# First attention, norms, stored rows and router logits in one batch loop, with a joint query and key weight

### What does this kernel compute?

```python
h = L0_tok(x); h = concatenate([h, txt], axis=1)
h = h + L0_attn(layernorm(h))          # changed
h = h + L0_ffn(layernorm(h))           # its norm, stored rows and router logits changed
...
def L0_attn(x, Wq, Wk, Wv):            # one head, width 192
    q, k, v = x @ Wq.T, x @ Wk.T, x @ Wv.T
    attn = softmax(q @ k.T) / sqrt(192)
    return attn @ v
def L0_ffn(x, router_w, Wg, Wu, Wd):   # 8 experts, the best 2 for each token
    logits = x @ router_w.T
...
```

### What does the change do?

The steps `norm_stats` "n0", `attention0`, `norm_stats` "n1" and the call of `norm_and_score` for "f0" become one new `attention0`, which `moe` calls in the place of `norm_and_score` (for "f1" it still calls that). It does:

- Before the loop TensorE turns Wq and Wk and multiplies them, so that scores are x (Wq^T Wk) x^T: one product with the joint weight (`queries`) takes the place of Q and of K.
- The loop over batches is written out (no hardware loop), one batch at a time, with the steps of several batches interleaved on each engine: in round n TensorE does router products of batch n-3, joint product and V of n, turn of the probabilities of n-1, turn of the rows of n+1, scores of n, turn of the normed rows of n-2, weighing of n-1.
- VectorE takes the statistics of each batch in the loop (`spread_of`), once for the attention's norm and once, behind the addition, for the next norm; GpSimd makes the reciprocal root by a power of -0.5 (`root_of`). Consecutive dependent VectorE operations wait on a semaphore (`link`).
- The normed rows are stored by SyncE in the loop, from four buffers (`rows2`).
- ScalarE makes all copies out of PSUM but the logits. `z`, `prob`, `probT` and `rows` have one buffer each, `xT` and `v` two; each product has a PSUM bank of its own.

```diff
-def attention0(k, WqT, WkT, WvT):
...
-def moe(k, name, E, routerT, w_in1, w_in2, w_down, b1, b2, after):
+def moe(k, name, E, score, w_in1, w_in2, w_down, b1, b2, after):
...
-        norm_and_score(k, name, routerT, logits, E, keep=b2 is not None, normed=normed)
+        score(logits, normed)
...
+def attention0(k, WqT, WkT, WvT, routerT, logits, normed, E):
+    nc, h, stats = k.nc, k.h, k.stats
+    KEPT = 4
+    with ExitStack() as ctx:
...
+        @block.sync
+        def _(sp):
+            for w, src in ((wq, WqT), (wk, WkT), (wv, WvT), (router, routerT)):
+                sp.dma_start(w[:], halves(src)).then_inc(S["w_in"], 16)
+            for b in range(B):
+                to = normed[b * N:(b + 1) * N].rearrange("(t p) d -> p t d", p=H2)
+                sp.wait_ge(S["rows2"], b + 1)
+                sp.dma_start(to[:, :, 0:D], rows2[b % KEPT][:]).then_inc(kept[b % KEPT], 16)
+                sp.dma_start(to[:, :, D:WIDE], rows2[b % KEPT][:, :, 128:D]).then_inc(kept[b % KEPT], 16)
+            for u in range(KEPT):
+                sp.wait_ge(kept[u], 32 * (B // KEPT))
+        @block.gpsimd
+        def _(pool):
+            def root_of(r, n):
+                pool.wait_ge(S[f"var{r}"], n + 1)
+                nc.gpsimd.tensor_tensor(root[r][:], var[r][:], half[:], ALU.pow).then_inc(S[f"root{r}"], 1)
+            nc.gpsimd.memset(half[:], -0.5).then_inc(S["half"], 1)
+            pool.wait_ge(S["half"], 1)
+            root_of(0, 0)
+            root_of(0, 1)
+            for n in range(B + 2):
+                if n >= 2:
+                    root_of(1, n - 2)
+                if n + 2 < B:
+                    root_of(0, n + 2)
+        @block.tensor
+        def _(pe):
+            def join_weights():
+                pe.wait_ge(S["w_in"], 64)
+                turn(pe, k, z_bank[0:H2], wq).then_inc(S["w_turned"], 1)
+                turn(pe, k, v_bank[0:H2], wk).then_inc(S["w_turned"], 1)
+                pe.wait_ge(S["w_kept"], 2)
+                for e in range(2):
+                    for d in range(2):
+                        last = pe.matmul(view(s_bank)[:, e, :], wq_rows[:, d, e * H2:e * H2 + H2], wk_rows[:, d, :],
+                                         start=(d == 0), stop=(d == 1))
+                last.then_inc(S["w_made"], 1)
+            def turn_in(n):
+                pe.wait_ge(S["rows"], n + 1)
+                pe.wait_ge(S["xT"], n)
+                turn(pe, k, t_bank[0:H2], rows).then_inc(S["turned"], 1)
+            def queries(n):
+                pe.wait_ge(S["xT"], n + 1)
+                pe.wait_ge(S["z"], n)
+                for e in range(2):
+                    for d in range(2):
+                        last = pe.matmul(view(z_bank)[:, e, :], both_w[:, d, e * H2:e * H2 + H2], xT[n % 2][:, d, :],
+                                         start=(d == 0), stop=(d == 1))
+                last.then_inc(S["y"], 1)
+            def values(n):
+                pe.wait_ge(S["v"], n)
+                times_turned(pe, view(v_bank), xT[n % 2], wv).then_inc(S["v_in"], 1)
+            def turn_probs(n):
+                pe.wait_ge(S["prob"], n + 1)
+                pe.wait_ge(S["probT"], n)
+                turn(pe, k, p_bank[0:H2], prob).then_inc(S["prob_turned"], 1)
+            def scores(n):
+                pe.wait_ge(S["z"], n + 1)
+                times_turned(pe, view(s_bank), z, xT[n % 2]).then_inc(S["scores"], 1)
+            def weigh(n):
+                pe.wait_ge(S["probT"], n + 1)
+                pe.wait_ge(S["v"], n + 1)
+                pe.wait_ge(S["added"], n)
+                times_turned(pe, view(o_bank), probT, v[n % 2]).then_inc(S["out"], 1)
+            def turn_normed(n):
+                pe.wait_ge(S["rows2"], n + 1)
+                pe.wait_ge(S["x2T"], n)
+                turn(pe, k, t2_bank[0:H2], rows2[n % KEPT]).then_inc(S["turned2"], 1)
+            def route_scores(n):
+                pe.wait_ge(S["x2T"], n + 1)
+                pe.wait_ge(S["logged"], n)
+                times_turned(pe, l_view(), x2T, router).then_inc(S["scored"], 1)
+            join_weights()
+            turn_in(0)
+            pe.wait_ge(S["w_kept"], 3)
+            for n in range(B + 3):
+                if n >= 3:
+                    route_scores(n - 3)
+                if n < B:
+                    queries(n)
+                    values(n)
+                if 1 <= n <= B:
+                    turn_probs(n - 1)
+                if n + 1 < B:
+                    turn_in(n + 1)
+                if n < B:
+                    scores(n)
+                if 2 <= n < B + 2:
+                    turn_normed(n - 2)
+                if 1 <= n <= B:
+                    weigh(n - 1)
+        @block.scalar
+        def _(act):
...
+            nc.scalar.activation(warm[:], k.ident[0:H2, 0:1], ACT.Exp)
+            keep(wq_rows, z_bank, "w_turned", 1, "w_kept")
+            keep(wk_rows, v_bank, "w_turned", 2, "w_kept")
+            keep(xT[0], t_bank, "turned", 1, "xT")
+            keep(both_w, s_bank, "w_made", 1, "w_kept")
+            for n in range(B + 2):
+                if n < B:
+                    keep(z, z_bank, "y", n + 1, "z")
+                    keep(v[n % 2], v_bank, "v_in", n + 1, "v")
+                if 1 <= n <= B:
+                    keep(probT, p_bank, "prob_turned", n, "probT")
+                if n + 1 < B:
+                    keep(xT[(n + 1) % 2], t_bank, "turned", n + 2, "xT")
+                if n >= 2:
+                    keep(x2T, t2_bank, "turned2", n - 1, "x2T")
+                if n < B:
+                    exps(n)
+        @block.vector
+        def _(dve):
+            done = [0]
+            def link(ins):
+                done[0] += 1
+                ins.then_inc(S["step"], 1)
+                dve.wait_ge(S["step"], done[0])
+            def spread_of(r, n):
+                for t in range(2):
+                    last = nc.vector.bn_stats(stats[:, 2 * n + t, :], h[:, 2 * n + t, :])
+                link(last)
+                for t in range(2):
+                    last = nc.vector.bn_aggr(mv[r][:, t, :], stats[:, 2 * n + t, :])
+                link(last)
+                nc.vector.tensor_scalar(var[r][:], mv[r][:, :, 1:2], EPS, None, ALU.add).then_inc(S[f"var{r}"], 1)
+            def norm_of(r, n, out, done_):
+                dve.wait_ge(S[f"root{r}"], n + 1)
+                for t in range(2):
+                    last = nc.vector.tensor_scalar(out[:, t, :], h[:, 2 * n + t, :], mv[r][:, t, 0:1], root[r][:, t, :],
+                                                   ALU.subtract, ALU.mult)
+                last.then_inc(S[done_], 1)
+            def norm_in(n):
+                if n:
+                    dve.wait_ge(S["turned"], n)
+                norm_of(0, n, rows, "rows")
+            def invert(n):
+                dve.wait_ge(S["prob"], n + 1)
+                link(nc.vector.tensor_scalar(den[:], psum_[n % 2][:], float(D) ** 0.5, None, ALU.mult))
+                link(nc.vector.reciprocal(rden[:], den[:]))
+            def add(n):
+                dve.wait_ge(S["out"], n + 1)
+                for t in range(2):
+                    last = nc.vector.scalar_tensor_tensor(out=h[:, 2 * n + t, :], in0=view(o_bank)[:, t, :], scalar=rden[:, t:t + 1],
+                                                          in1=h[:, 2 * n + t, :], op0=ALU.mult, op1=ALU.add)
+                last.then_inc(S["added"], 1)
+                dve.wait_ge(S["added"], n + 1)
+                spread_of(1, n)
+            def norm_out(n):
+                if n >= KEPT:
+                    dve.wait_ge(kept[n % KEPT], 32 * (n // KEPT))
+                norm_of(1, n, rows2[n % KEPT], "rows2")
+            def keep_logits(n):
+                dve.wait_ge(S["scored"], n + 1)
+                nc.vector.tensor_copy(logits[:, 2 * n:2 * n + 2, :], l_view()).then_inc(S["logged"], 1)
+            def highest(n):
+                dve.wait_ge(S["scores"], n + 1)
+                nc.vector.tensor_reduce(nmax[:], view(s_bank), AXX, ALU.max, negate=True).then_inc(S["nmax"], 1)
+            spread_of(0, 0)
+            norm_in(0)
+            spread_of(0, 1)
+            for n in range(B + 3):
+                if 2 <= n < B + 2:
+                    invert(n - 2)
+                    add(n - 2)
+                if n + 1 < B:
+                    norm_in(n + 1)
+                if n + 2 < B:
+                    spread_of(0, n + 2)
+                if 2 <= n < B + 2:
+                    norm_out(n - 2)
+                if n >= 3:
+                    keep_logits(n - 3)
+                if n < B:
+                    highest(n)
...
-            lambda: norm_stats(k, "n0", taken=False),
-            lambda: attention0(k, a["L0_attn_WqT"], a["L0_attn_WkT"], a["L0_attn_WvT"]),
-            lambda: norm_stats(k, "n1", taken=False),
-            lambda: moe(k, "f0", 8, a["L0_ffn_router_wT"], a["L0_ffn_WgT"], a["L0_ffn_WuT"], a["L0_ffn_WdT"], None, None,
+            lambda: moe(k, "f0", 8,
```

(56 more changed lines are left out.)

4 lines of the change are left out of this document (3 added, 1 removed).

### What does the profiler show before the change?

The page is one execution under the profiler, slowest core; times in us unless marked ns, Lnnn a source line. Parts: engine busy times, 40 slices in busy tenths (PEclk is TensorE's granted clock), DMA queues, the critical chain, the costliest instruction groups (busy, mean ns, idle before and its releaser), DMA issues. The chain is left out here.

```text
span 2818.2 us, 52993 instructions
## 1 busy us (share of the span) xinstructions
PE 2382.4 (85%) x18125; PEld 2085.6 (74%) x18125; DVE 1390.6 (49%) x3840; ACT 868.4 (31%) x2077; POOL 419.8 (15%) x501
## 2 busy tenths in 40 slices
PE   5885899995478658999799976799979899999997
PEld 4774799995366547898678865587756788888886
DVE  2336433333577763111268864455557637273554
ACT  0331122221255412333223221234434434342430
POOL 0001323321000004444312210100001101010000
PEclk8996999998699858999899975799988999999999
DMA  3002445543000016777400000100000272635455
GB/s 99 0 0 62 150 132 175 155 140 81 22 0 0 9 51 199 230 212 226 129 17 17 9 1 1 27 9 8 6 14 16 72 201 51 179 79 145 113 134 163
DMA packets 241406, 234.65 MB, mean 83 GB/s; under 512 B 29272, under 2 KB 222862, under 8 KB 241166
## 3 DMA queue, kind: packets, MB, share of 16 engines
q1 hardware_dynamic: 224046, 201.53, 25.5%
q0 software_dynamic: 11520, 27.54, 2.9%
q10 hardware_dynamic: 5728, 4.17, 0.6%
HBM read 277.92 MB, written 35.45 MB: 111 GB/s over the span
## 5 line engine op out<-in xcount | busy, mean ns | idle before, releaser
L852 PE MATMUL f_pg<-f_vxT,f_w 128*128 128x128 f32 x2112 | 262.6, 279 | 3.0 <-DVE f_vxT L922 3.0
L852 PEld LDWEIGHTS f_pg<-f_vxT,f_w 128*128 128x128 f32 x2112 | 252.9, 195 | 8.3 <-DVE f_vxT L922 4.4
L864 PE MATMUL f_po<-f_wd,f_hid 128*128 128x192 f32 x1440 | 254.3, 326 | 1.2 <-DVE f_vout L948 0.7
L864 PEld LDWEIGHTS f_po<-f_wd,f_hid 128*128 128x128 f32 x1440 | 231.2, 190 | 2.0 <-issue 1.7
L933 DVE TENSOR_TENSOR f_hid<-f_silu,f_pg 128x128 f32<-128x128 f32 x336 | 81.6, 285 | 219.6 <-ACT f_silu L901 205.0
L825 POOL DMA_INDIRECT f_answers<-f_vout,f_to_row x120 | 118.8, 990 | 421.7 <-DVE f_vout L946 250.9
L906 ACT ACTIVATE f_hid<-f_pg,f_b 128x128 f32<-128x128 f32 x384 | 111.2, 369 | 190.1 <-issue 104.5
L901 ACT ACTIVATE f_silu<-f_pg 128x128 f32<-128x128 f32 x336 | 78.2, 277 | 293.3 <-PE f_pg L858 275.6
L922 DVE COPY f_vxT<-f_pt 128x256 f32<-128x256 f32 x120 | 50.7, 422 | 210.8 <-PE f_pt L844 207.9
L858 PE MATMUL f_pg<-f_vxT,f_wr 64*128 64x128 f32 x2112 | 151.2, 285 | 0.0
L1614 DVE TENSOR_REDUCE a_low<-a_s_bank 96x6 f32<-96x1152 f32 x64 | 86.6, 1354 | 113.0 <-PE a_s_bank L1469 112.6
(11 more groups left out here) (372 smaller groups left out, 4841.9 us busy)
## 6 DMA issues: line engine op xcount, KB each, us to landing
f_wd<-in_L_ffn_W SPq DMA_DIRECT2D x64, 576.0 KB
f_wd<-in_L_ffn_WdT SPq DMA_DIRECT2D x56, 576.0 KB
f_w<-in_L_ffn_W SPq DMA_DIRECT2D x64, 384.0 KB
f_w<-in_L_ffn_WgT SPq DMA_DIRECT2D x56, 384.0 KB
f_w<-in_L_ffn_WuT SPq DMA_DIRECT2D x56, 384.0 KB
s_w<-in_w SPq DMA_DIRECT2D x64, 288.0 KB, 3.8
f_wr<-in_L_ffn_W SPq DMA_DIRECT2D x128, 96.0 KB
s_w<-in_w SPq DMA_DIRECT2D x64, 192.0 KB, 4.3
```

The source lines that it names most:

```text
L852: pe.matmul(pg[j][:, a * ROWS:(a + 1) * ROWS], lift[a][r][:, j * 128:j * 128 + 128], xT[r][:, 0, :], start=(a == 0), stop=False, skip_grou ...
L864: last = pe.matmul(po[:, 0:D], hid[r][:, j, :], wd[r][:, j, :], start=(at == 0), stop=(at == FC - 1))
```

### How long did it take before?

| | us |
|---|---|
| median of 3 runs | 2805.95 |
| profiled execution, own time | 2819.95 |
| its span | 2818.2 |
| PE busy | 2382.4 |
| PEld busy | 2085.6 |
| DVE busy | 1390.6 |
| ACT busy | 868.4 |
| POOL busy | 419.8 |

### What happened to the run time?

New time over old: 0.9722, so faster.

The changed kernel takes 2728.7 us, the median of 4 runs (2724.58 to 2730.51), against 2805.49 us for the kernel before beside it (4 runs, 2804.64 to 2808.35): a ratio of 0.9722, with its interval 0.9706 to 0.9739. The profiled execution took 2729.98 us, its span is 2728.0.

What follows compares the result with a forecast made beforehand. Chained stages on the path that sets the end bound the kernel, TensorE the new loop: 10.8 + 12.8 + 6.2 + 89.7 + 12.6 = 132.1 against 206.88 us, so 2805.95 - 74.8 = 2731 us, range 2718 to 2750.

Steps and rivals of the forecast that it cites:

- Handovers hide, TensorE decides: New loop: TensorE runs without gaps at 6.9 us a batch, the tightest handover having 0.8 us in hand.
- rival of handovers: New loop: each batch still takes 8.95 us, losing 27 us of the gain, for 2758 us; chance 0.08.
- GpSimd holds VectorE up: Rival, new loop: GpSimd's powers stall VectorE's norms, 9 us over 14 batches, for 2740 us; chance 0.12.
- The clock: TensorE's clock: grant 1.00 once the loop runs, the lower level (group 2.52 instead of 1.30) at the start.
- the start: Loading and joining weights up to the first round, counted at the lower clock level: 10.8 us.
- rival of a low clock: New loop at 1.2 GHz: each batch 6.9 us more, 97 in all, so slower at 2828 us; chance 0.04.
- warm start: Rival, start of the stage: the higher clock level comes with the first products, 7 us less, 2724 us; chance 0.08.
- The end: From behind batch 15's scores to the next block, three rounds as a bare chain: 12.6 us.
- weighing 15 to 5.3: Step of the end: batch 15's weighing follows the turn at 4.0 and ends at 5.3 us.
- rounds 0 and 1: First two batches, partly at the low clock level and without the later steps: 6.9 + 5.9 us.
- rounds 3 to 15: The loop's full rounds, 13 x 6.9 = 89.7 us.
- What comes behind: 0: Routing and experts behind the changed stages start from the same state, only earlier: 0 us change.

Runs made afterwards that it cites:

- warm kernel: The changed kernel with 16 idle identity products on TensorE ahead of the wait for the weights: 2733.18 us, ratio 0.9733.
- tail kernel: The changed kernel with batch 15's weighing moved ahead of the turn of batch 14's normed rows: 2730.17 us, ratio 0.9723.
- joint weight alone: The kernel before with only Q's and K's weights joined, old statistics, two-batch turns and scoring kept: 2799.73 us, ratio 0.997.
- loop alone: The changed kernel with Q and K made separately, without the joint weight: 2745.03 us, ratio 0.9784.
- the filled one: The kernel before with the joint weight and 6 idle identity products behind each turn's weighing: 2788.11 us, ratio 0.9929.

### Why was the prediction right?

- *Handovers hide, TensorE decides.* Shown: rounds of 6.87 without a wait, one group more makes 8.18, and from round 3 on 0.6 us more for VectorE cost nothing, 1.65 made it the bound. The rival of handovers (8.95 a batch) is out.
- *GpSimd holds VectorE up.* Out: norms of 0.67 beside a power and without one, no wait of TensorE on `rows2` in the loop.
- *The clock.* Right in the loop (1.00 over rounds 2 to 15) and at the start (groups of 2.3 to 2.5). The rival of a low clock is out here, and so is a warm start; the warm kernel shows what that one would have been worth: 5.3 us where 7 were estimated.
- *The end.* The one term that was clearly off: 12.6 against 14.28. The step ("weighing 15 to 5.3") priced that group at the higher level although it called the chain bare there; behind a wait it ran at the lower one, and the tail kernel, where the group doesn't stand behind the wait for VectorE, has it at 1.22. Of the rest the start was 0.1 too long in the sum, rounds 0 and 1 0.5 too short, rounds 3 to 15 0.7 too long, so 133.5 stands against 132.1. That the routing starts at 179.66 where 179.5 was forecast is luck: `embed` ended 1.2 us earlier than in the kernel before. That the whole gain is 76.8 where 74.8 were forecast is in part luck too, as the changed stages gave 73.4.
- *What comes behind: 0.* By two sets of medians the kernel gained 76.8 and 75.9 us, from `embed` to the routing 71.6 to 73.4, so by these 2 to 5 us lie outside the changed stages. Whether they do isn't settled: spans behind the routing are 2557 to 2564 us in four profiles with the old loop and 2542 to 2557 in nine with the new one, while one stage of one program alone differed by 7.4 us between two executions.

What each half brings, from `embed` to the routing: before 206.9 and 205.2; joint weight alone 196.0; loop alone 148.5; both 133.5 and 133.6. The loop is worth 57 to 58 us and the joint weight 15 in the new loop but 9 to 11 in the old stages. The sum had 16 x 1.30 = 20.8 for the joint weight, less the joining at the start: in a loop without gaps all of a removed group is gained, in one with gaps the clock took part of it back. Why the clock falls in every turn of one kernel and in some turns of the other is not settled by these runs, and what the interleaving, the written-out loop and the copies moved to ScalarE are worth apart from each other, none of them tells.

### What carries over to other kernels?

Write down the busiest engine's instructions of one round and then, for each handover, when it is wanted and when it is ready; where all are ready with time to spare, the round is the plain sum, and the smallest spare time says how much may still be added. Where an engine idles each round, work taken out of it may not come out of the time, so merge the stages before trimming products. Read a change of a few us between two landmarks, one ahead of the changed stages and one behind them, in two executions, not from the difference of two spans.

### What did the hardware show that was not expected?

Idle products in a gap shortened a turn from 16.96 to 15.29 us, and 3.65 us of them during a load took 5.3 us off the start.

A stage that the edit did not touch had another clock level: the scoring stage had 0.62 in three executions of two kernels and 0.50 in the one profiled execution of the third (the filled one), with TensorE busy for 30.89 of its 34.11 us. Whether what ran before it decides this, or the single execution, isn't shown. The Trainium skill's "TensorE: Matmul & The Clock Gate", section "What's actually happening", says that activity releases the throttle. By TensorE's busy time the loop agrees (101.10 of 101.10 us busy at 1.00), and this stage does not: its last 10.37 us, from 226.91 on, are 8-wide products without a gap, at 0.50. No run here shows why.
